# A graph-attention stack on one core: order of VectorE's work around a group, and who applies the leaky result

### What is the reference?

```python
h = relu(layernorm(x)); x = x + L0(h, adj)
h = relu(layernorm(x)); x = x + L1(h, adj)
h = relu(layernorm(x)); x = x + L2(h, adj)
h = relu(layernorm(x)); x = x + L3(h, adj)

def L1(x, adj):
    attn_a = sigmoid(concat([adj @ x, x]) @ Wa.T + ba)      # attn_b alike with Wb, bb
    h = x @ W_sa
    scores = (h @ a_left)[:, None] + (h @ a_right)[None, :]
    e = where(adj != 0, exp(-leaky_relu(scores, 0.01)), 0)
    x_a = (e / (sum(e, axis=1) + 1e-5)) @ h
    x_b = adj @ (x @ W_gcnb) + b_gcnb
    return sigmoid(attn_a * x_a + attn_b * x_b)

def L3(x, adj):
    for l in range(2):                                      # layers 3 and 4 of the kernel
        Wh, Ws = split(x @ W_stack[l])
        a = softmax(Wh @ Ws.T) * adj
        x = leaky_relu(a @ Wh + x, 0.01)
    return x
```

### Which lines change?

In layer 1, VectorE's `attention` for the next step is issued ahead of what follows the group, and ScalarE copies the transposed features ahead of the exponential. In layers 3 and 4, `result` moves from the start of VectorE's step to its end, one step earlier; the leaky result moves from VectorE to ScalarE's Prelu, and in layer 4 the last sum moves to GpSimd. The bank of a transposed sum is free once `result` has read it, as before. ScalarE's copy of the transposed features goes ahead of the exponential in layers 2 and 3, in layer 3 ahead of the evacuation too.

```diff
--- before.py
+++ after.py
@@ -110,9 +110,9 @@
     "top_mm": each(GROUPS), "top_red": each(GROUPS), "diag": each(GROUPS),
     "max_mm": each(GROUPS), "subbed": each(subtracted(PAIRS, True)), "subbed_dve": each(subtracted(PAIRS, False)), "exp_done": each(PAIRS), "weighed": {3: PAIRS, 4: PAIRS},
     "summed": each(PAIRS), "acc_out": {2: GROUPS}, "hi_done": each(PAIRS), "lo_done": each(PAIRS),
-    "multiplied": each(PAIRS), "out_evac": each(GROUPS), "out_mm": each(NB), "x_done": {2: NB, 3: NB, 4: 2 * NB},
+    "multiplied": each(PAIRS), "out_evac": each(GROUPS), "out_mm": each(NB), "x_done": each(NB), "added": {4: NB},
     "base_set": {2: GROUPS}, "var": {2: NB}, "rstd": {2: NB}, "shift": {2: NB},
-    "h_done": {2: NB, 3: NB}, "h_mm": {2: NB, 3: NB}, "h_out": {2: NB, 3: NB}, "chain": {},
+    "h_done": each(NB), "h_mm": {2: NB, 3: NB}, "h_out": {2: NB, 3: NB}, "chain": {},
 }
 
 
@@ -626,7 +626,7 @@
             def store_group(n, g):
                 s = layers[n]
                 if n == 4:
-                    sp.wait_ge(*s.at("x_done", 2 * done_blocks(g, GB[g] - 1)))
+                    sp.wait_ge(*s.at("added", done_blocks(g, GB[g] - 1)))
                     sp.dma_start(several(out, g), x_g[:, 0:GB[g]]).then_inc(s["stored"], 16)
                     return
                 sp.wait_ge(*s.at("h_out", done_blocks(g, GB[g] - 1)))
@@ -917,7 +917,7 @@
                 if kind == "max":
                     pe.wait_ge(*s.at("max_out", a + 1))
                 if kind == "out":
-                    pe.wait_ge(*s.at("x_done", (2 if n == 4 else 1) * (done_blocks(a, b) - 1) + 1))
+                    pe.wait_ge(*s.at("x_done", done_blocks(a, b)))
                 if kind == "h":
                     pe.wait_ge(*s.at("h_out", done_blocks(a, b)))
 
@@ -1266,6 +1266,8 @@
                     adj_hi_part(p + 1)
                 if p + 3 < PAIRS:
                     leaky_logit(p + 3)
+                if g >= 1 and 0 <= step - 10 < GB[g - 1]:
+                    turned_h_copy_1(g - 1, step - 10)
                 if 0 <= p + 2 < PAIRS:
                     exponential_1(p + 2)
                 if p >= 0 and step == STEPS - 1:
@@ -1277,8 +1279,6 @@
                         tanh(g - 1, step - 5)
                     if 0 <= step - 8 < GB[g - 1]:
                         normalised_1(g - 1, step - 8)
-                    if 0 <= step - 10 < GB[g - 1]:
-                        turned_h_copy_1(g - 1, step - 10)
             att_copy(GROUPS - 1)
             sum_copy_1(GROUPS - 1)
 
@@ -1399,6 +1399,12 @@
                 act.activation(h_g[:, k, :], x_g[:, k, :], ACT.Relu, bias=stat_g[:, k, 10:11],
                                scale=stat_g[:, k, 9:10]).then_inc(s["h_done"], 1)
 
+            def leaky(n, g, k):
+
+                s = layers[n]
+                act.wait_ge(*s.at("x_done", done_blocks(g, k)))
+                act.activation(x_g[:, k, :], x_g[:, k, :], ACT.Prelu, alpha=0.01).then_inc(s["h_done"], 1)
+
             def turned_h_copy(n, g, k):
                 s = layers[n]
                 act.wait_ge(*s.at("h_mm", done_blocks(g, k)))
@@ -1418,8 +1424,12 @@
                         sum_copy(g)
                     if 0 <= p + 1 < PAIRS:
                         hi_part(n, p + 1)
+                    if n < 4 and g >= 1 and 0 <= step - H_STEP[n] - 1 < GB[g - 1]:
+                        turned_h_copy(n, g - 1, step - H_STEP[n] - 1)
                     if n > 2 and q < PAIRS:
                         evacuate(n, q)
+                    if n > 2 and g >= 1 and 0 <= step - 1 < GB[g - 1]:
+                        leaky(n, g - 1, step - 1)
                     if step == TOPS_AT + 1 and 0 <= g + 1 < GROUPS:
                         max_copy(n, g + 1)
                     if 0 <= p + 3 < PAIRS:
@@ -1429,8 +1439,6 @@
                     if g >= 1:
                         if n == 2 and 0 <= step - 2 < GB[g - 1]:
                             normalised(g - 1, step - 2)
-                        if n < 4 and 0 <= step - H_STEP[n] - 1 < GB[g - 1]:
-                            turned_h_copy(n, g - 1, step - H_STEP[n] - 1)
                 out_copy(n, GROUPS - 1)
 
             act.wait_ge(consts_in, 32)
@@ -1443,10 +1451,15 @@
                     if n == 3 and g == 2:
                         for k in range(GB[-1]):
                             normalised(GROUPS - 1, k)
+                    if n == 4 and g == 2:
+                        for k in range(GB[-1]):
+                            leaky(3, GROUPS - 1, k)
                     if n > 2 and g == 4:
                         for k in range(GB[-1]):
                             turned_h_copy(n - 1, GROUPS - 1, k)
                 attend(n)
+            for k in range(GB[-1]):
+                leaky(4, GROUPS - 1, k)
 
 
 
@@ -1729,6 +1742,8 @@
 
             for p in range(-1, PAIRS):
                 g, step = divmod(p, STEPS)
+                if p + 1 < PAIRS:
+                    attention(p + 1)
                 if g >= 1:
                     if 0 <= step - 1 < GB[g - 1]:
                         mix_read(g - 1, step - 1)
@@ -1742,8 +1757,6 @@
                         shift_1(g - 1, step - 8)
                     if 0 <= step - 7 < GB[g - 1]:
                         result_1(g - 1, step - 7)
-                if p + 1 < PAIRS:
-                    attention(p + 1)
                 if p >= 0:
                     add_up_1(p)
 
@@ -1908,23 +1921,14 @@
                     dve.wait_ge(*s.at("base_set", g + 1))
                 else:
                     dve.wait_ge(*s.at("base_in", 16 * (g + 1)))
-                per = 2 if n == 4 else 1
                 dve.scalar_tensor_tensor(out=x_k, in0=bank[:, 0:D], scalar=stat_g[:, k, 11:12], in1=x_k, op0=ALU.mult,
                                          op1=ALU.add).then_inc(s["x_done"], 1)
-                dve.wait_ge(*s.at("x_done", per * (done - 1) + 1))
                 if n == 2:
+                    dve.wait_ge(*s.at("x_done", done))
                     link(s, dve.bn_stats(stat_g[:, k, 0:6], x_k))
                     link(s, dve.bn_aggr(stat_g[:, k, 6:8], stat_g[:, k, 0:6]))
                     dve.tensor_scalar(stat_g[:, k, 8:9], stat_g[:, k, 7:8], LN_EPS, None, ALU.add)\
                        .then_inc(s["var"], 1)
-                    return
-                leaky = dve.scalar_tensor_tensor(out=x_k, in0=x_k, scalar=0.01, in1=x_k, op0=ALU.mult, op1=ALU.max)
-                if n == 3:
-                    leaky.then_inc(s["h_done"], 1)
-                    return
-                link(s, leaky)
-                dve.wait_ge(*s.at("extra_in", 16 * (g + 1)))
-                dve.tensor_tensor(x_k, x_k, h_g[:, k, :], ALU.add).then_inc(s["x_done"], 1)
 
             def shift(g, k):
 
@@ -1938,10 +1942,10 @@
                 for p in range(-LEAD, PAIRS):
                     g, step = divmod(p, STEPS)
                     q = p + LEAD
-                    if g >= 1:
+                    if n == 2 and g >= 1:
                         if 0 <= step - 1 < GB[g - 1]:
                             result(n, g - 1, step - 1)
-                        if n == 2 and 0 <= step - 2 < GB[g - 1]:
+                        if 0 <= step - 2 < GB[g - 1]:
                             shift(g - 1, step - 2)
                     if n > 2 and 0 <= p + 2 < PAIRS:
                         weigh(n, p + 2)
@@ -1961,6 +1965,8 @@
                         reduce_tops(n, g + 1)
                     if q % STEPS == STEPS - 1 and q // STEPS + 1 < GROUPS:
                         query_lo_part(n, q // STEPS + 1)
+                    if n > 2 and g >= 1 and step < GB[g - 1]:
+                        result(n, g - 1, step)
 
             dve.wait_ge(consts_in, 32)
             for n in (2, 3, 4):
@@ -2101,6 +2107,13 @@
                 nc.gpsimd.tensor_tensor(stat_g[:, k, 9:10], stat_g[:, k, 8:9], minus_half[:, 0:1], ALU.pow)\
                   .then_inc(s["rstd"], 1)
 
+            def add_old(g, k):
+
+                s = layers[4]
+                pool.wait_ge(*s.at("h_done", done_blocks(g, k)))
+                pool.wait_ge(*s.at("extra_in", 16 * (g + 1)))
+                nc.gpsimd.tensor_tensor(x_g[:, k, :], x_g[:, k, :], h_g[:, k, :], ALU.add).then_inc(s["added"], 1)
+
             def add_bias(g):
 
                 s = layers[2]
@@ -2116,6 +2129,8 @@
                         lo_part(n, p + 1)
                     if 0 <= p + 4 < PAIRS and POOL_SUBTRACTS[p + 4]:
                         subtract_top(n, p + 4)
+                    if n == 4 and g >= 1 and 0 <= step - 2 < GB[g - 1]:
+                        add_old(g - 1, step - 2)
                     if n == 2:
                         if g >= 1 and 0 <= step - 1 < GB[g - 1]:
                             rstd_of(g - 1, step - 1)
@@ -2128,6 +2143,8 @@
                 if n == 2:
                     for k in range(GB[-1]):
                         rstd_of(GROUPS - 1, k)
+            for k in range(GB[-1]):
+                add_old(GROUPS - 1, k)
 
 
```

### Where does the old version spend its time?

The page is one execution under the profiler, slowest core; times in us unless marked ns, Lnnn a source line. Parts: engine busy times, 40 slices in busy tenths (PEclk is TensorE's granted clock), DMA queues, the critical chain, the costliest instruction groups (busy, mean ns, idle before and its releaser), DMA issues. The chain is left out here.

```text
span 2917.0 us, 43574 instructions
## 1 busy us (share of the span) xinstructions
PE 2671.0 (92%) x15160; PEld 2496.7 (86%) x15160; DVE 2184.1 (75%) x3946; ACT 1527.4 (52%) x2775; POOL 1901.5 (65%) x1244
## 2 busy tenths in 40 slices
PE   3999989999888989999999899999998899999997
PEld 3777778888888878999999789999997699999996
DVE  7888876777777757777777547777778367877787
ACT  4777756555555542444444545555555355555544
POOL 4555526777777722878888508777787057777776
PEclk9999999999999999999999999999999999999999
DMA  4444452233333314334333213333334213333233
GB/s 158 154 158 159 162 182 76 82 99 101 94 93 91 115 47 147 98 109 130 119 108 94 84 53 99 106 105 98 118 109 134 77 60 103 104 108 104 91 98 107
DMA packets 176188, 315.91 MB, mean 108 GB/s; under 512 B 13792, under 2 KB 115552, under 8 KB 172640
## 3 DMA queue, kind: packets, MB, share of 16 engines
q1 hardware_dynamic: 175968, 313.13, 34.2%
HBM read 275.59 MB, written 37.49 MB: 107 GB/s over the span
## 5 line engine op out<-in xcount | busy, mean ns | idle before, releaser
L2087 POOL TENSOR_TENSOR wts_lo<-ring,wts_hi 128x768 fp32r<-128x768 f32 (+1 forms) x351 | 630.5, 1797 | 326.3 <-ACT wts_hi L1376 325.7
L2095 POOL TENSOR_TENSOR ring<-ring,top_m 128x768 f32<-128x768 f32 (+1 forms) x321 | 594.1, 1852 | 241.3 <-ACT top_m L1365 241.3
L1002 PE MATMUL ps<-wts_hi,values 128*128 128x384 f32 (+1 forms) x1404 | 491.3, 350 | 35.6 <-POOL wts_lo L2087 32.5
L967 PE MATMUL ps<-q_hi,keys 128*128 128x384 f32 (+1 forms) x1404 | 479.9, 342 | 38.6 <-ACT ring L1345 14.8
L1004 PE MATMUL ps<-wts_lo,values 128*128 128x384 f32 (+1 forms) x1404 | 470.8, 335 | 0.0
L1006 PE MATMUL ps<-wts_hi,values 128*128 128x384 f32 (+1 forms) x1404 | 470.8, 335 | 0.0
L969 PE MATMUL ps<-q_hi,keys 128*128 128x384 f32 (+1 forms) x1404 | 466.8, 333 | 0.0
L968 PE MATMUL ps<-q_lo,keys 128*128 128x384 f32 (+1 forms) x1404 | 466.8, 332 | 0.0
L1376 ACT ACTIVATE wts_hi<-ring 128x768 fp32r<-128x768 f32 (+1 forms) x351 | 287.2, 818 | 336.1 <-PE ps L1006 327.5
L1841 DVE TENSOR_TENSOR ps<-ps,ring 128x384 f32<-128x384 f32 (+1 forms) x648 | 354.9, 548 | 58.6 <-ACT ring L1345 24.1
L1002 PEld LDWEIGHTS ps<-wts_hi,values 128*128 128x128 f32 x1404 | 267.6, 191 | 52.3 <-POOL wts_lo L2087 42.8
(11 more groups left out here) (197 smaller groups left out, 6078.4 us busy)
## 6 DMA issues: line engine op xcount, KB each, us to landing
adj_ring<-in_adj_t SPq DMA_DIRECT2D x312, 384.0 KB, 3.1
adj<-in_adj_t SPq DMA_DIRECT2D x104, 384.0 KB, 3.1
row_in<-in_adj SPq DMA_DIRECT2D x26, 1024.0 KB, 5.3
row_in<-in_adj SPq DMA_DIRECT2D x26, 640.0 KB, 4.0
adj_ring<-in_adj_t_end SPq DMA_DIRECT2D x39, 256.0 KB, 3.1
ht_g<-ht_mid SPq DMA_DIRECT2D x24, 384.0 KB, 4.1
ht_mid<-hto_g SPq DMA_DIRECT2D x16, 384.0 KB, 4.8
ring<-ht_mid SPq DMA_DIRECT2D x16, 384.0 KB, 5.7
```

What stands on the lines that cost most here:

```text
L967: pe.matmul(bank, keys[:, i, 0, of_j], q_hi[:, i, 0:GW[g]], start=(i == 0), stop=False)
L1002: pe.matmul(bank, values[:, jb, 0, of_d], hi[:, u, 0:wide], start=(jb == 0), stop=False, skip_group_check=True)
L2087: nc.gpsimd.tensor_tensor(wts_lo[:, t % 2, :, 0:wide], slot_of(t), wts_hi[:, t % 2, :, 0:wide].bitcast(F32), ALU.subtract)\
L2095: nc.gpsimd.tensor_tensor(slot_of(t), slot_of(t), top_m[:, None, 0:GW[g]].broadcast_to((P, 2, GW[g])), ALU.subtract).then_inc(s["subbed"], 1)
```

### How fast was the old version?

| | |
|---|---|
| time, median of 3 runs | 2916.88 us (2916.86 to 2919.37) |
| the profiled execution's own time | 2918.81 us |
| its span | 2917.0 us |
| TensorE (PE) busy | 2671.0 us, 92% |
| VectorE (DVE) busy | 2184.1 us, 75% |
| ScalarE (ACT) busy | 1527.4 us, 52% |
| GpSimd (POOL) busy | 1901.5 us, 65% |
| mean granted TensorE clock | 0.989 |

### What was expected?

TensorE was taken to bound every changed stage except short stalls, the only time to win. Terms 37 + 29 + 8 = 74 us, so 2916.9 - 74 = 2843 us, 8 times in 10 within 2815 to 2875 us.

### Faster or slower?

The changed kernel takes 2807.99 us (median of 4 runs, 2807.29 to 2809.10); the kernel before, on the same chip, takes 2918.12 us.

A forecast was written before the change was run, and what follows sets the result against it.

The forecast's parts named there:

- Layer 1, forecast 37 us: Layer 1: three quarters of TensorE's 48.7 us of waits for masked weights' low part and transposed-features copy go, 37 us.
- Layers 3 and 4, forecast 29 + 8 = 37 us: Layers 3 and 4: 29 us from moving `result` behind the product with adj, 8 us from shorter low-part waits.
- the wait for the low part of the weights: Layers 3 and 4: 26.6 us of TensorE waits, ramps included, shortened by VectorE's relief; 8 us taken.
- the 29 us: Layers 3 and 4: three quarters of 38.7 us of evacuation, bank and transposed-features stalls, blamed on `result` preceding the adj product.
- The 128.6 us of leaky results and sums: Layers 3 and 4: VectorE loses 52 leaky results and 26 sums, 128.6 us busy, none itself on TensorE's path.
- ScalarE and GpSimd would hide the work: Layers 3 and 4: ScalarE and GpSimd, at shares of 52% and 65%, should hide the operations taken from VectorE.
- The way to a slower kernel: ScalarE's Prelu and GpSimd's operations await VectorE's late `result`: 0.5 us in some 70 steps, about 2950 us; slower 0.04.

### Why the time fell by 110 us where 74 were forecast

The main cause of the gain is that VectorE is no longer late with what the other engines wait for. In layers 3 and 4 that comes from taking two operations off it, the leaky result and the last sum: with both back on VectorE the kernel took 2855.4 us instead of 2808.0. In layer 1 it comes from making the mask first: with only that undone it took 2843.5 us. The rest is ScalarE's early copies of the turned features: 13.0 us in layer 1 (2821.0 us with that one undone) and 13.0 us in layer 3.

The forecast failed in two steps. In the number, it added up waits of TensorE and put at nothing what a wait costs beside its own length: TensorE's busy time fell by 27.5 us in layers 1, 3 and 4. Its idle time there fell by 84.7 us, which alone gives 2832 us, inside the forecast range. In the mechanism, it called the leaky results and last sums harmless and credited layers 3 and 4 to a move that changes nothing.

**Layer 1, forecast 37 us, measured 52.** The mechanism was right: TensorE's 48.7 us of waits, for the low part of the masked weights and for the copy of turned features, went altogether. The forecast had taken three quarters of them, "since VectorE's total work in these steps stays the same and some of it will still be late". TensorE's idle time fell by 39.3 us, close to the 37, but not for that reason: what kept it from falling further was a new wait of 15.2 us, for VectorE to read the bank of the mixed sums. The other 12.7 us of the gain are busy time. VectorE's time did not stay the same either: in layer 1 it ran the same 842 instructions in 443.7 us instead of 471.9. The sum with the base fell from a mean of 1671 to 795 ns, because a GpSimd operation was running at its start in 16 of the 26 cases instead of 24, and the product with the gate from 894 to 484 ns. VectorE also no longer stands 48 us for the mixing matmuls and 32 us for GpSimd's root, since the mask and the matmuls run meanwhile.

**What a wait costs TensorE beside its own length.** The forecast left it out. TensorE's busy time fell by 12.7 us in layer 1 and 14.8 us in layers 3 and 4 with the same matmuls. In layer 1 before the change, around a wait of 2.43 us (stretch, length, busy time and number of instructions of PE, PEld, DVE, ACT, POOL, then granted clock, DMA share, GB/s):

```profile
560.00:564.00 4.00, 1.79 (x11) 1.48 (x9) 3.26 (x7) 1.62 (x3) 1.64 (x1) 1.00 0.16 36
564.00:568.00 4.00, 3.78 (x13) 3.68 (x14) 3.18 (x6) 1.46 (x3) 2.47 (x3) 0.58 0.18 66
568.00:572.00 4.00, 3.12 (x19) 2.79 (x18) 2.59 (x6) 2.51 (x5) 2.53 (x3) 1.00 0.34 98
```

The timeline of TensorE there (start, duration, wait before it):

```profile
561.28 0.34 PE L832 MATMUL ps<-adj_lo,values 128*128 128x384 f32 x1
561.46 0.33 PE L834 MATMUL ps<-adj_hi,values 128*128 128x384 f32 x1
564.22 0.44 PE L830 MATMUL ps<-att_hi,keys 128*128 128x384 f32 x1 [2.43 <-POOL att_lo L2046]
564.50 0.42 PE L832 MATMUL ps<-att_lo,keys 128*128 128x384 f32 x1
564.72 0.52 PE L834 MATMUL ps<-att_hi,keys 128*128 128x384 f32 x1
565.04 0.52 PE L830 MATMUL ps<-att_hi,keys 128*128 128x384 f32 x1
```

Two costs can be read here. The first is the clock. Soon after the wait the matmuls follow each other at 0.32 us instead of 0.18: the granted clock is at its lower level, 1.2 GHz instead of 2.4 GHz, and 0.58 of full on the mean of these 4 us. The Trainium skill, "TensorE: Matmul & The Clock Gate", section "What's actually happening", says that "the default state is throttled, and activity releases the throttle"; this trace agrees, with the clock at half behind a stretch in which TensorE was busy 1.79 us of 4. In layers 1, 3 and 4 the trace has the lower clock for 65 us before and for 39 us after the change, and TensorE was busy for 52 and 27 us of it. A matmul at 0.32 instead of 0.18 us loses 0.14 of 0.32, so the clock's part is some 11 of the 27.5 us (an estimate from these figures).

The second is the start again after a wait. The last matmul before it counts as busy for its whole 0.33 us, where others are followed after 0.18, and the first one behind it is followed after 0.28 us, still ahead of the slow clock: together 0.25 us. TensorE's busy time in these layers is in 112 unbroken stretches before and 52 after; 60 fewer at 0.25 us are 15 us. The two estimates make 26 of the 27.5 us; no experiment separated them.

With the mask put back behind what follows a group, layer 1 took 24.5 us more of idle and 11.7 us more of busy time; with ScalarE's copy of the turned features put back, 6.2 and 6.2 us. Some 3 us of either busy time are the difference between two executions of one program.

**Layers 3 and 4, forecast 29 + 8 = 37 us, measured 60.** The waits named went, and all of them: 38.7 us for the evacuation, the bank and the turned features, where three quarters, 29 us, had been taken, and some 8 us of the wait for the low part of the weights (26.6 to 18.2), where 8 had been taken. TensorE's idle time fell by 45.4 us and its busy time by 14.8. But the reason given for the 29 us was wrong. They were put down to `result` standing ahead of the product with adj, and its move was to end them. The move changes nothing: VectorE's instructions come in the same order with `result` at the end of one step as at the start of the next. With the leaky result and the sum back on VectorE at the new place, the waits for the evacuation and the bank stayed at 14.8 and 13.7 us; with `result` at the old place and both operations gone, the kernel took 2808.05 us, like the whole change. The wait for the turned features (10.1 us) took another part of the change: it went with ScalarE's early copy, also where the two operations stayed on VectorE. The forecast had read a step's text and not the order of the engine's instructions. That the waits it named went all the same is luck: two other parts of the change ended them.

**The 128.6 us of leaky results and sums were called "none of it on TensorE's path by itself".** This was the step of the mechanism that failed most. They stood in the chain that ends at TensorE. The chain of waits before the change, in layer 4 from 2440 to 2466 us, by line:

```profile
by line: issue 21.2%; DVE x_g L1921 16.2%; DVE acc L1889 10.0%; DVE ring L1868 7.3%; PE ps L1002 7.2%; POOL wts_lo L2087 7.1%; PE ps L1004 5.7%; PE ps L1006 5.1%; DVE ps L1841 4.5%; DVE x_g L1912 3.8%; ACT wts_hi L1376 3.2%; PE ps L968 2.7%
```

The leaky result (L1921) is its largest named part; the time of the last sum (L1927) behind it is in the part called issue. One block spent 2.11 and 1.95 us on the two operations ahead of the next product, in a step whose 24 matmuls take 24 x 0.176 = 4.2 us. Measured, they cost 47.4 us, 6.6 in layer 3 with one in a block and 38.3 in layer 4 with two. And their length was the point, not their number: 78 stand-ins of the same width that read PSUM cost 6.3 us. The means of 1610 and 1728 ns for 256 columns, beside 484 ns for the sum that reads PSUM, were a sign that they waited for something, and the forecast used them as durations without asking. Of these 78 operations, 64 ended 0.28 us after a GpSimd operation that ran beside them; the other 14 took 0.42 to 0.43 us. The Trainium skill, "SBUF — State Buffer", section "Who interferes with whom", says that a VectorE instruction with two SBUF inputs contends with a GpSimd instruction that reads SBUF, and that the order of issue decides which of them is blocked. The trace agrees on both sides: where GpSimd was first, VectorE's operation ends 0.3 us after GpSimd's (2451.94 against 2451.65 us), and where VectorE was first by 0.04 us, in the changed kernel at 562 us, its sum took 0.41 us and GpSimd's subtraction 2.09 instead of some 1.85 us.

**That ScalarE and GpSimd would hide the work** was right. Prelu takes 21.2 us in all, 410 ns each, GpSimd's sums 19.6 us, 757 ns each, and TensorE has no new wait in layers 3 and 4. The way to a slower kernel, in which ScalarE and GpSimd wait in order for VectorE and so are late with exponentials and low parts, did not come about.

**The range.** Its lower end, 2815 us, allowed for 102 us of waits. Idle time fell by 84.7 us in the three layers, so the waits alone would have left the time inside the range; the 27.5 us of busy time put the kernel at 2808 us.

### What carries over to other kernels?

A mean duration several times that of a similar operation of the same width may be a wait in disguise: lay the two engines' timelines side by side before pricing it, and ask what moving or removing it frees. Before crediting a move inside a loop, write out the engine's instructions across the seam between two steps; a move from the start of a step to the end of the one before is none. And where TensorE stalls often, add to the stalls what each costs in busy time: here 27.5 us beside 84.7 us of idle time in layers 1, 3 and 4. Read the clock's part of it off the granted clock, and do not take all of it for the clock's: here it was some 11 us.

### What was not expected of the hardware?

The same VectorE instruction over 128x256 elements took 0.42 to 2.11 us, by what GpSimd did at its start, while an instruction with one input in PSUM took 0.482 to 0.488 us in all 78 cases. Nor is it only the operations with two wide inputs in SBUF that are drawn out: the product with the gate in layer 1, with one input of 256 columns in SBUF, took 0.34 to 0.36 us in ten cases of the kernel before and 0.81 to 1.47 us in the other sixteen, all of which ended 0.15 us after a GpSimd operation.

Short waits cost more than the list of waits shows. With ScalarE's copy put back in layer 1, a wait of 6.7 us in all, in eight pieces of at most 1.5 us, came with 3 to 6 us more of TensorE's busy time. Which part of that is the clock's and which the start again after each piece was not separated by a run.
